# New keys without a mask in a cross-attention and expert kernel, and three changes of order

## The diff under test

1. The products with the new keys take each item's own 56 keys: 56 moving columns in place of 112, both items' results in the same columns 0 to 55 of the bank. The mask and the tile `tails` go; the maximum is taken from the bank itself, over 56 columns.
2. The exponential of these scores becomes two, one for each item, on its own 64 partitions and into its own 56 columns of `probs`; the columns of the other item are set to zero once, at the start, by GpSimd.
3. The router's first rows are transposed ahead of the last output projection instead of behind it.
4. The gate product of step 7 goes ahead of the router's second rows, and the gate product of step 8 ahead of the wait for them and of the weight rows of expert 0's second half.
5. The loads of the keys of items 6 and 7 alternate by part, and the first load of expert 0's weights goes behind the first parts of the value rows of items 6 and 7.

```diff
-            for b in (6, 7):
-                for part in range(SB):
+            for part in range(SB):
+                for b in (6, 7):
                     load_columns(b, part)
             for part in range(SB):
                 for b in (4, 5):
                     load_rows(b, part)
-            load_first(0)
             for part in range(SB):
                 for b in (6, 7):
                     load_rows(b, part)
+                if part == 0:
+                    load_first(0)
...
-            made(pool.memset(mask[:, :], MASKED))
-            made(pool.memset(mask[0:HALF, 0:SQ], 0.0))
-            made(pool.memset(mask[HALF:P, SQ:PT], 0.0))
+            made(pool.memset(probs[:, KV:KV + PT], 0.0))
...
-                act.activation(probs[:, KV:KV + PT], tails[:, :], ACT.Exp, bias=nm[:, n:n + 1],
-                               scale=sq[:, n:n + 1], accum_out=rs[:, 4 * n + 3:4 * n + 4]).then_inc(exp_done, 1)
+                for h in range(2):
+                    q = slice(h * HALF, (h + 1) * HALF)
+                    ins = act.activation(probs[q, KV + h * SQ:KV + (h + 1) * SQ], tail[q, 0:SQ], ACT.Exp, bias=nm[q, n:n + 1],
+                                         scale=sq[q, n:n + 1], accum_out=rs[q, 4 * n + 3:4 * n + 4])
+                ins.then_inc(exp_done, 1)
...
-                if n >= 1:
-                    dve.wait_ge(exp_done, 4 * n)
-                link(dve.tensor_tensor(tails[:, :], tail[:, 0:PT], mask[:, :], ALU.add))
-                link(dve.tensor_reduce(mx[:, 4 * n + 3:4 * n + 4], tails[:, :], AXX, ALU.max))
+                link(dve.tensor_reduce(mx[:, 4 * n + 3:4 * n + 4], tail[:, 0:SQ], AXX, ALU.max))
...
-                        ins = mm(tail[h * HALF:(h + 1) * HALF, 0:PT], qT[:, k, n * PT + h * SQ:n * PT + h * SQ + HALF],
-                                 kT[:, k, n * PT:(n + 1) * PT], start=k == 0, stop=k == KD - 1,
+                        ins = mm(tail[h * HALF:(h + 1) * HALF, 0:SQ], qT[:, k, n * PT + h * SQ:n * PT + h * SQ + HALF],
+                                 kT[:, k, n * PT + h * SQ:n * PT + (h + 1) * SQ], start=k == 0, stop=k == KD - 1,
                                  tile_position=(0, h * HALF), skip_group_check=True)
...
             up(0)
+            router_rows(0)
             output_projection(3)
-            router_rows(0)
             gate_up(1)
...
             down(3)
+            gate(7)
             pe.wait_ge(rmax_ready, 3)
             router_rows(1)
-            gate_up(7)
+            up(7)
+            gate(8)
             pe.wait_ge(w16T_ready, 2)
             weight_rows(0, wb_ps[:, LATE], LATE)
-            gate_up(8)
+            up(8)
             pe.wait_ge(wb_ready, 2)
             weight_rows(1, wb_ps, ALL)
```

More of the change, by code:

```diff
@@ L59 @@
 TOP_P = 0.9
-MASKED = -3.0e38
 WARM = 10
-AVERAGE_STEPS, IDENT_STEPS, CONSTS = 1, 3, 12
+AVERAGE_STEPS, IDENT_STEPS, CONSTS = 1, 3, 10
 USED = HALF + SQ
@@ L138, in build @@
         probsT = sb("probsT", [P, (CH + 1) * PT])
-        tails = sb("tails", [P, PT])
         on = sb("on", [P, D])
@@ L149, in build @@
         ident = sb("ident", [P, P])
-        mask = sb("mask", [P, PT])
         average = sb("average", [P, P])
```

## What the kernel has to compute

```python
def attention(x, k_cache, v_cache, wq, wk, wv, wo):     # x: (8, 56, 256), caches: (8, 1500, 256)
    q, k_new, v_new = (einsum('bsd,ed->bse', x, w) for w in (wq, wk, wv))
    k = concatenate([k_cache, k_new], axis=1)
    v = concatenate([v_cache, v_new], axis=1)
    attn = softmax(einsum('bqd,bkd->bqk', q, k) / 16, axis=-1)
    return einsum('bqd,ed->bqe', einsum('bqk,bkd->bqd', attn, v), wo)

def experts(x, router_w, gate_w, up_w, down_w):          # x: (448, 256), 8 experts of 512 hidden
    w = top_p_weights(softmax(x @ router_w.T), 0.9)
    return sum(((silu(x @ gate_w[e].T) * (x @ up_w[e].T)) @ down_w[e].T) * w[:, e:e+1] for e in range(8))

x = x + attention(layernorm(x), ctx, ctx, wq, wk, wv, wo)
return x + experts(layernorm(x), router_w, gate_w, up_w, down_w)
```

## The kernel as it stood

| | before |
|---|---|
| time, median of 3 runs | 204.45 us (204.41 to 204.56) |
| profiled execution: its time, its span | 204.11 us, 202.3 us |
| TensorE matmul busy | 197.0 us (97%) |
| TensorE weight load busy (overlaps) | 162.4 us (80%) |
| VectorE busy | 135.6 us (67%) |
| ScalarE busy | 91.5 us (45%) |
| chain that ended last: TensorE, ScalarE, VectorE | 92%, 3%, 2% |
| granted TensorE clock | 1.00 mean |

### Profiler output for the unedited kernel

One profiled execution on the slowest core, in us unless ns is written; L12 is line 12 of the kernel. 1 busy time (PEld: TensorE's weight loads), 2 busy tenths in 40 slices (PEclk: granted clock), 3 DMA queues, 4 the chain that ended last, 5 costly groups with the idle time before them and its releaser, 6 DMA issues.

```text
span 202.3 us, 3393 instructions
## 1 busy us (share of the span) xinstructions
PE 197.0 (97%) x1219; PEld 162.4 (80%) x1219; DVE 135.6 (67%) x311; ACT 91.5 (45%) x189; POOL 5.0 (2%) x16
## 2 busy tenths in 40 slices
PE   8999999999999999999999999999999999999993
PEld 8846746646555768998999999999999999999993
DVE  0675553347548897976868787878778787876643
ACT  2333635305305576575543635445363545544250
POOL 7200000000000000000000000000000000000000
PEclk9999999999999999999999999999999999999999
DMA  4999999999999999400989494591799500000003
GB/s 150 410 412 411 407 402 408 407 408 407 408 413 408 408 415 418 202 2 1 29 198 168 101 247 20 174 175 11 235 120 28 22 5 0 0 0 0 3 0 91
DMA packets 11456, 41.09 MB, mean 203 GB/s; under 512 B 1392, under 2 KB 2608, under 8 KB 11440
## 3 DMA queue, kind: packets, MB, share of 16 engines
q1 hardware_dynamic: 11312, 40.76, 65.1%
q10 hardware_dynamic: 128, 0.11, 0.2%
HBM read 39.03 MB, written 0.46 MB: 195 GB/s over the span
## 4 chain that ended last, share of the span: by engine, by line
PE 92%; ACT 3%; DVE 2%; issue 1%; POOL 0%; POOLq 0%
PE scores L964 29%; PE ptb L1000 17%; PE ob L1070 10%; PE scores L1098 10%; PE ob L964 8%; PE ptb L866 2%; PE tail L874 2%; PE mb L1058 2%; PE scores L866 1%; PE tail L1119 1%; PE ob L1081 1%; PE ptb L927 1%; ACT probs L482 1%; PE ptb L893 1%; DVE rows L859 1%; PE ob L917 1%
## 5 line engine op out<-in xcount | busy, mean ns | idle before, releaser
L510 ACT CAST hhi<-rows 128x448 fp32r<-128x448 f32 (+1 forms) x33 | 18.2, 555 | 50.9 <-DVE rows L797 46.6
L803 DVE TENSOR_TENSOR hlo<-rows,hhi 128x448 fp32r<-128x448 f32 (+1 forms) x33 | 20.1, 611 | 19.4 <-ACT hhi L510 19.1
L964 PE MATMUL scores<-x2hi,whi 128*128 128x448 f32 (+1 forms) x116 | 30.5, 344 | 0.1
L964 PE MATMUL scores<-x2lo,whi 128*128 128x448 f32 (+1 forms) x116 | 29.9, 339 | 0.0
L964 PE MATMUL scores<-x2hi,wlo 128*128 128x448 f32 (+1 forms) x116 | 29.7, 337 | 0.0
L682 DVE TENSOR_TENSOR wlo<-ring,whi 128x768 fp32r<-128x768 f32 x28 | 26.8, 957 | 2.5
L1000 PE MATMUL ptb<-hhi,wlo 128*128 128x448 f32 (+1 forms) x68 | 23.3, 342 | 0.0
L430 ACT CAST whi<-ring 128x768 fp32r<-128x768 f32 x28 | 23.3, 831 | 0.0
L1000 PE MATMUL ptb<-hlo,whi 128*128 128x448 f32 (+1 forms) x68 | 23.2, 341 | 0.0
L1000 PE MATMUL ptb<-hhi,whi 128*128 128x448 f32 (+1 forms) x68 | 23.2, 341 | 0.0
L964 PEld LDWEIGHTS scores<-x2hi,whi 128*128 128x128 f32 x116 | 20.3, 188 | 2.2 <-issue 0.9
(11 more groups left out here) (219 smaller groups left out, 266.6 us busy)
## 6 DMA issues: line engine op xcount, KB each, us to landing
rows<-ctx_n SPq DMA_DIRECT2D x24, 512.0 KB, 13.1
ring<-ctx_t SPq DMA_DIRECT2D x24, 500.0 KB, 9.1
ring<-wffn SPq DMA_DIRECT2D x14, 768.0 KB, 8.9
rows<-w32T SPq DMA_DIRECT2D x6, 224.0 KB, 11.3
first<-wffn SPq DMA_DIRECT2D x1, 768.0 KB, 16.3
first<-wffn SPq DMA_DIRECT2D x2, 384.0 KB, 15.8
x<-xp SPq DMA_DIRECT2D x1, 512.0 KB, 5.1
wkv<-wproj SPq DMA_DIRECT2D x1, 512.0 KB, 10.3
```

Of the source, the lines that this page charges most:

```text
L510: act.copy(hhi[b % 2][:, t], hid[b % 2][:, t]).then_inc(hhi_done, 1)
L803: dve.tensor_tensor(hlo[b % 2][:, t], hid[b % 2][:, t], hhi[b % 2][:, t].bitcast(F32), ALU.subtract).then_inc(hlo_done, 1)
L964: ins = mm(dst, w[k], xx[:, k, t], start=n == 0, stop=n == 3 * KD - 1)
```

## A guess before measuring

TensorE was taken to bound the kernel everywhere the change acts. Terms: 0.5 (new-key products) + 0.5 (late order) - 0.2 (first round) = 0.8 us saved, so 203.65 us; expected 203.6 us, between 202.8 and 204.3.

## Timing with the edit

Change in run time: +0.54%.

The changed kernel takes 205.69 us (median of 5 runs, 205.56 to 205.90), the kernel before 204.45 us: ratio 1.0054, 95% interval 1.0040 to 1.0068. It is slower by 1.2 us, where 0.8 us less was forecast.

A forecast was written before the change was run, and what follows sets the result against it.

The forecast's parts named there:

- a slower end: Later weight rows hold up VectorE's hidden products by about 1 us, narrower products gain nothing: 205.0 us; no chance given.
- The new-key products: Products with the new keys, 56 moving columns for 112: about 0.12 us saved a round, 0.5 us over four rounds.
- The supposed floor: 0.053 us a record, from the score scale product with 4 moving columns, taken as the least a new-key product takes.
- The first round: Two exponentials on ScalarE take about 0.8 us, transposes come up to 0.35 us later, less 0.12 us: 0.2 us lost.
- the first round's 0.12 us: What the shorter new-key products give back in the first round against the transposes' delay of up to 0.35 us.
- The router rows in the wait for the attention's low part: Router rows, 0.39 us of TensorE, move into the 0.3 us wait for the attention's low part and fill it.
- The gate products ahead of the second router rows: First half of expert step 7, moved ahead of the second router rows, covers TensorE's 0.2 us wait.
- The stalls: TensorE's longest waits after the start, 0.3 and 0.2 us, which the late order fills: together 0.5 us saved.
- The loads: Loads make TensorE wait nowhere before the change; their new order should change nothing.

## Review

### Why the prediction was wrong

**The main cause.** The change dropped two tiles of 448 bytes, and with that moved the tiles allocated behind them. In about 480 expert products the distance of the two operands in SBUF (the address of the moving operand, the 448 columns, less that of its weights, modulo 256 bytes) went from 64 to 128, and each took 204 ns on average in place of 200, at a granted clock of 1.00 in both: 1.9 us lost, which the 0.7 us that the change gained elsewhere only reduced to 1.2. With unused tiles in the old places, and all else of the change, the kernel took 203.78 us, 0.67 us below the kernel before by its ratio of 0.9967; with the places alone changed, the old kernel took 206.37 us. Moving the weights instead, so that the distance was 64 again, gave 203.85 us; with the moving operands back in their old places but the distance kept at 128 by moved weights it was 205.75 us. So it is the distance between the two operands, not where either lies alone.

**The step that failed.** The prediction took the durations of all instructions that the change doesn't touch as given, and summed only the touched ones. The full expert steps, half of the time, were no term of its sum; they measured 1.9 us more. Its story of a slower end, that weight rows made later would hold up VectorE, was another one and didn't happen: in the run with the old places, TensorE's expert steps went at 1.20 us for six products, as before.

**The new-key products** were to save 0.12 us a round, since a product with 4 moving columns and equal weights took 0.053 us a record. The four rounds went from 0.60, 0.38, 0.54 and 0.54 us to 0.45, 0.23, 0.38 and 0.38 us: 0.6 us in all, with 0.5 forecast. The supposed floor isn't one: the second round's 0.38 us for eight records, 0.048 us each, already lay below it before the change.

**The first round** was to lose 0.2 us net, and did, though the term was mis-sized: the two exponentials take 1.01 us together where 0.8 was expected. From the first product with the cached keys to the second round's first one it takes 26.57 - 11.30 = 15.27 us with the old places, 25.90 - 10.88 = 15.02 us before: 0.25 us lost. (That first product starts at 10.73 to 11.30 us in the profiles of the kernel before, the changed one and the one with the old places, so all leads here are counted from it.) The prediction also counted the first round's 0.12 us twice, among the four rounds and again against the exponentials. The chain of the kernel before, for these leads:

```profile
10.88 1.83 PE scores L1098 x8
...
25.90 5.18 PE scores L1098 x24
...
74.92 0.86 PE scores L964 x6
...
78.26 1.35 PE scores L964 x12
```

**The router rows in the wait for the attention's low part** were to bring 0.3 us. They fill the wait: with the old places TensorE leads the kernel before by 0.23 us at the first expert step and by 0.61 us at the second. But most of that is given back 4 us later, where TensorE comes to the last transposes of the tokens before VectorE has normalized them. The chain of the kernel before, there:

```profile
79.90 2.20 PE scores L964 x18
82.10 0.39 PE tail L866 x4
```

The chain of the changed kernel, at the same place:

```profile
79.50 1.54 PE scores L960 x12
81.04 0.04 issue
...
81.29 0.42 DVE xn L621
81.71 0.04 issue
81.75 0.60 PE tail L862 x4
```

VectorE's chain to the normalized tokens (`xn`) starts with the output projection's result, and the router rows ahead of it brought that no earlier: from the start of the first expert step to VectorE's addition of it are 78.11 - 75.11 = 3.00 us with the old places, 77.91 - 74.92 = 2.99 us before. The chain, which had gone through TensorE alone, now goes through VectorE. From the start of these products to the product after the transposes it takes 82.35 - 79.50 = 2.85 us, before 82.48 - 79.90 = 2.58 us: 0.27 us given back. The run with the old places gives back as much: its lead falls from 0.61 to 0.35 us.

**The gate products ahead of the second router rows** were to bring 0.2 us, and brought 0.4: the wait of 0.24 us is gone, and the router rows take 0.39 us in the stream where they had taken 0.54 us behind the wait. With the old places the lead grows from 0.35 us at the product after the transposes to 0.74 us at 96 us, among the full steps.

**The sum** of the touched work, read off the run with the old places: 0.6 from the new-key products, 0.4 lost by the exponentials, 0.1 kept of the router rows, 0.4 from the gate products, together about 0.7 us; 0.8 was forecast, or about 0.65 with the first round's 0.12 us counted once. That the sums agree is in part luck: the new-key and gate products brought more than their terms, the router rows kept 0.1 of 0.3 us, as the path through VectorE that took the rest was no part of the prediction. The stalls and the first round's exponentials were rightly named, and a side effect of the allocation was more than twice as large as all of it.

**The loads** were to make TensorE wait nowhere. No load stands in its list of waits, but in the changed kernel it stood still for 0.27 us in the last weighted sum (32 records in 3.91 us in place of 3.60):

```profile
72.44 1.51 PEld L1066 LDWEIGHTS ob<-rows,probsT 125*56 125x56 f32 x16 [0.53 <-issue]
```

These 16 records need the last part of item 7's value rows, and its load landed at 72.33 us, 0.11 us before them. In the changed kernel with the experts' hidden tiles moved by 64 bytes the load landed at 72.73 us, and the same records, again after a gap, began at 72.83 us. Before the change it landed at 72.36 us, and TensorE, a little later there, came to them just then (72.46 us, no gap); with the old places it landed at 72.35 us, and TensorE came at 72.57 us. So the new order didn't move this load, but there was no room ahead of it: what is gained before it can be lost in waiting for it.

**What the runs don't show** is the mechanism between the two reads. A weight load lasts 188 ns in the trace and overlaps the product before it, so the weights of one product are read while another's columns stream; that these two reads get in each other's way would fit, but no run separates it from other causes that depend on the distance. The Trainium skill, TensorE: Matmul & The Clock Gate, "Step-by-step: what each phase is for", says: "Loading the next tile's weights doesn't steal SBUF read bandwidth from the running matmul." No run tests that sentence by itself; that 4 ns of a product depend on where weights and columns lie relative to one another sits badly with it. The Trainium skill, SBUF — State Buffer, "Operand start alignment", gives rules for an operand's start that it calls a matter of legality, not speed, and says that its runs timed nothing; here, where the operands start costs 2% of the pace of these products. That the distance counts modulo 256 bytes, and not by a longer period, rests on two pairs of kernels: the two fast distances are 256 bytes apart, two of the slow ones 512.

### What to carry to other kernels

Removing or resizing a tile moves all that is allocated behind it, so a change that drops scratch space also changes where the operands of distant products lie; compare the pace of untouched products before and after, ahead of any story about the touched ones. If they differ without a wait and at the same clock, put unused tiles in the old places: one run separates the effect of the change from that of the layout. Where products with 448 moving columns fill the time, the distance of moving operand and weights modulo 256 bytes is a size to set on purpose; here 64 was the best of the three tried (64, 128 and 192), and a few hundred bytes of padding bought 1.9 us.

### What was not expected of the hardware

- A product of 448 columns takes 200 ns, 202 ns or 204 ns on average by the distance of 64, 192 or 128 bytes (modulo 256) from its weights to its moving operand, at a granted clock of 1.00. Distance 0 was not tried with 448 columns.
- The slower pace is no fixed price of certain operands. Before the change the starts of the products lie 197, 202 and 201 ns apart, over and over; after it 211, 200, 210, 195 and 204 ns, a cycle of five that runs on across the groups of six.
- Products of 224 columns with the same tiles don't show it, in the first expert's half steps: for the first half of the tokens six take 0.67 to 0.68 us at a distance of 128 as at 64. For the second half the moving operand starts 896 bytes on, so that the distances are 0 after the change and 192 with the old places: 24 products take 2.68 us in both.
- Two exponentials over 56 columns and 64 partitions took 1.01 us of ScalarE, one over 112 columns and 128 partitions 0.46 us: a quarter of the elements each, and splitting one in two more than doubled the time. Each brings its own read of the row sums, 0.2 us, and the next instruction started only 0.01 to 0.02 us after that read, where it had started 0.12 us before its end.
